# Spare products of the identity behind the first-pass scores in the opening of the second attention

**Trace summary.** How to read it: one execution, slowest core, us unless ns; L and a number is a source line. 1 busy time by engine, 2 the same in 40 slices (tenths; PEclk the granted TensorE clock), 3 DMA queues, 4 the chain that set the end, 5 groups by cost and what they waited for, 6 DMA issues and landing times. The chain is left out here.

```text
span 3264.5 us, 52288 instructions
## 1 busy us (share of the span) xinstructions
PE 3086.6 (95%) x18912; PEld 2496.1 (76%) x18912; DVE 2135.1 (65%) x5253; ACT 1571.9 (48%) x2551; POOL 76.1 (2%) x156
## 2 busy tenths in 40 slices
PE   6999999999998999989979999999999989999899
PEld 6999999987777444368879999999878764443687
DVE  5777777776765677454647777777766656773535
ACT  4555555553232576633335555555532325765322
POOL 0000000000001011000000000000000010110000
PEclk9999999999998699889989999999999986998899
DMA  1000000012420000032100000000124200000321
GB/s 55 20 20 19 19 19 19 20 49 62 115 81 20 1 1 1 1 120 76 61 26 20 20 19 19 19 19 20 51 68 117 71 20 1 1 2 1 104 68 55
DMA packets 119020, 122.66 MB, mean 38 GB/s; under 512 B 24640, under 2 KB 82752, under 8 KB 118848
## 3 DMA queue, kind: packets, MB, share of 16 engines
q1 hardware_dynamic: 118848, 120.39, 12.4%
HBM read 103.59 MB, written 16.78 MB: 37 GB/s over the span
## 5 line engine op out<-in xcount | busy, mean ns | idle before, releaser
L664 PE MATMUL heads0b_fill<-heads0b_w,xT_hi 128*128 128x384 f32 x1024 | 266.4, 341 | 11.7 <-DVE heads0b_w L938 11.7
L664 PE MATMUL heads0a_fill<-heads0a_w,xT_hi 128*128 128x384 f32 x1024 | 265.7, 340 | 1.0 <-DVE xT_lo L300 1.0
L703 PEld LDWEIGHTS heads0b_agg_ps<-heads0b_vn,heads0b_attn 128*128 128x128 f32 x2048 | 244.8, 193 | 14.8 <-DVE heads0b_attn L981 5.3
L703 PE MATMUL heads0b_agg_ps<-heads0b_vn,heads0b_attn 128*128 128x128 f32 x2048 | 251.1, 277 | 5.2 <-DVE heads0b_attn L981 2.9
L703 PEld LDWEIGHTS heads0a_agg_ps<-heads0a_vn,heads0a_attn 128*128 128x128 f32 x2048 | 244.2, 192 | 14.9 <-DVE heads0a_attn L981 5.3
L703 PE MATMUL heads0a_agg_ps<-heads0a_vn,heads0a_attn 128*128 128x128 f32 x2048 | 250.3, 277 | 5.2 <-DVE heads0a_attn L981 2.9
L981 DVE TENSOR_TENSOR heads0b_attn<-heads0b_aff 128x1024 f32<-128x1024 f32 x128 | 156.7, 1224 | 112.7 <-PE heads0b_agg_ps L703 67.9
L981 DVE TENSOR_TENSOR heads0a_attn<-heads0a_aff 128x1024 f32<-128x1024 f32 x128 | 156.8, 1225 | 111.6 <-PE heads0a_agg_ps L703 68.0
L664 PEld LDWEIGHTS heads0b_fill<-heads0b_w,xT_hi 128*128 128x128 f32 x1024 | 185.1, 190 | 13.5 <-DVE heads0b_w L938 12.1
L664 PEld LDWEIGHTS heads0a_fill<-heads0a_w,xT_hi 128*128 128x128 f32 x1024 | 184.2, 190 | 3.0 <-DVE xT_lo L300 1.2
L664 PE MATMUL heads0b_fill<-heads0b_w,xT_lo 128*128 128x384 f32 x512 | 172.8, 337 | 0.0
(11 more groups left out here) (536 smaller groups left out, 7408.3 us busy)
## 6 DMA issues: line engine op xcount, KB each, us to landing
heads0a_w_raw<-in_Wkv SPq DMA_DIRECT2D x15, 384.0 KB, 4.1
heads0b_w_raw<-in_Wkv SPq DMA_DIRECT2D x15, 384.0 KB, 4.0
gu0a_raw_gu<-in_gu_words SPq DMA_DIRECT2D x11, 512.0 KB, 4.9
gu0b_raw_gu<-in_gu_words SPq DMA_DIRECT2D x11, 512.0 KB, 4.7
out0a_wo_raw<-in_Wo SPq DMA_DIRECT2D x16, 256.0 KB, 4.1
out0b_wo_raw<-in_Wo SPq DMA_DIRECT2D x16, 256.0 KB, 4.1
heads0a_w_raw<-in_Wqg SPq DMA_DIRECT2D x15, 256.0 KB, 3.5
heads0b_w_raw<-in_Wqg SPq DMA_DIRECT2D x15, 256.0 KB, 3.4
```

Source lines behind the costliest of these rows:

```text
L664: mm = pe.matmul(out, xT[x][:, k, j * P:(j + 1) * P], w[y][:, k, :], start=(k == 0 and (x, y) == PAIRS[0]), stop=(k == KD - 1 and (x, y) = ...
L703: mm = pe.matmul(agg_ps[:, t, :], attn[j % 2][:, t * P:(t + 1) * P], vn[e][:, j, :], start=(j == 0 and t % HALF == 0), stop=(j == NT - 1), ...
```

**Old kernel.**

| | before |
|---|---|
| median of 3 runs | 3265.46 us (3264.46 to 3265.52) |
| the profiled execution | 3266.48 us, span 3264.5 us |
| mean granted clock of TensorE | 0.948 |
| TensorE busy | 3086.6 us (95%) |
| VectorE busy | 2135.1 us (65%) |
| ScalarE busy | 1571.9 us (48%) |

**Task.**

```python
q = (x @ Wq.T).reshape(b, s, G, GS, HD)      # G = 8 groups, GS = 4 heads each, HD = 16
k = (x @ Wk.T).reshape(b, s, G, HD)
v = (x @ Wv.T).reshape(b, s, G, HD)
scores = jnp.einsum('bqgjd,bkgd->bgjqk', q, k) / np.sqrt(HD)
scores = jnp.where(mask, -jnp.inf, scores)
w = jax.nn.softmax(scores, axis=-1)
ctx = jnp.einsum('bgjqk,bkgd->bqgjd', w, v).reshape(b, s, D)
```

**Change tried.** In the opening turn, from step 6 to step 23, each pair of pass-1 products is followed by 2 to 5 products of the 128x128 float32 identity with itself. They go into the first 128 columns of `sum_ps`, a bank that nobody reads before `weigh` starts it anew. The number is `used // 128 + 1`, with `used` the columns of the pair that count: 2, 3, 4 or 5 for 128, 256, 384 or 512. Over the 18 steps that makes 75 products for each sequence, 150 in all. They wait for nothing and signal nothing.

```diff
+def stir(pe, out, ident, n):
+
+    for _ in range(n):
+        pe.matmul(out, ident[:], ident[:], start=True, stop=True)
...
                 if g + 1 < G1 and (g >= 0 or n >= EARLY):
                     pass1(g + 1, n // NP1, n % NP1)
+                if g < 0 and n >= EARLY + 2:
+                    stir(pe, sum_ps[:, 0:P], ident, P1[n % NP1][3] // P + 1)
                 if g >= 0:
```

**Effect.** Run time stayed within half a per cent, up by 0.22%.

The changed kernel takes 3271.52 us as a median of 20 runs (3261.91 to 3281.78), beside 3264.99 us for 20 runs of the kernel before (3257.86 to 3268.84). The ratio is 1.0022, with a 95% interval of 1.0015 to 1.0028: slower, by 6.5 us between the medians. The runs of the changed kernel also spread over 20 us, against 11 us before. The profiled execution took 3271.38 us, with a span of 3269.4 us.

A forecast was written before the change was run, and what follows sets the result against it. VectorE's maxima and TensorE alternate in the opening; TensorE bounds turn 0's start. Opening some 6 us longer, turn 0 9 to 10 us shorter: net 3 to 4 us per sequence, 7 us in all, so 3258 us (3240 to 3285, 8 in 10).

The forecast's parts named there:

- Turn 0 then runs at full clock: Turn 0, after the opening: the clock raised in the opening holds, making turn 0 9 to 10 us shorter per sequence.
- a gain of turn 0 put at 9 to 10 us: Turn 0: a full clock in its first 31 us gives back 9.8 us in each sequence.
- the openings' growth beyond 6 us: Opening: spare products lengthen it some 6 us, about 4 us before the clock rises and 1 to 3 us afterwards.
- the clock would rise within about 8 us of the first spare product: Opening: clock rises within about 8 us, as it rose around 1038 us during dense full-array projections.
- a pair of 512 columns with its five spare products: Opening: VectorE takes 1.29 us for such a pair; five spare products alone take TensorE 1.2 us at full clock.
- a product at 0.244 us: Full-clock price from the first attention, 1024 products in 250 us; 75 are 18 us, about 37 us at half clock.
- the 31 us at half clock: First 31 us of turn 0, where TensorE bounds: half clock, 116 records per 20 us against 170 later.
- its way to the other side: Clock stays low through opening or falls as turn 0 starts: kernel ends near 3285 us; slower by over 0.2%, chance 0.33.

**Why the prediction was wrong.**

The prediction was 3258 us, 7 us faster than before. Measured were 3271.52 us beside 3264.99 us, 6.5 us slower. The main cause of the measured outcome: the 75 spare products lengthened each opening by 6 to 8 us of TensorE's own time (27.7 us became 36.0 and 33.8 us), and the high clock that they brought was worth at most 7.5 us in the turn behind it, and that only where it held. In the profile it held, but for 4 us, in the first sequence (turn 0 in 36.0 us, from 43.5) and fell in the second (43.0 us), which leaves 6.4 us of loss in the two.

The step that failed is "Turn 0 then runs at full clock", which the sum took for both sequences: it was so in the first only. The two sequences together were to take 7 us less and took 6.4 us more, a miss of 13.4 us. Of it 7.0 us are the fall of the clock in the second sequence, 4.0 us a gain of turn 0 put at 9 to 10 us in place of 7.5, twice, and 2.4 us the openings' growth beyond 6 us.

- That the clock would rise within about 8 us of the first spare product was nearly right: it rose after 9 and 4 us. That it was the products' work in the array, and neither their number nor TensorE's busy time, was shown by products of a 32x32 corner of the identity, as many and nearly as long: with TensorE busy for 100% of the opening the clock stayed at 0.50, and the kernel took 3314.85 us where the one before took 3260.99 us on that chip.
- That a pair of 512 columns with its five spare products would take TensorE longer than its maxima take VectorE was right (1.74 against 1.29 us), but its size was too low. The prediction put a product at 0.244 us and the opening's growth at 6 us, 4 us until the clock rose and 1 to 3 us after it. Measured were 0.26 us at full and 0.49 us at half clock, and 8.3 and 6.1 us of growth: 5.9 and 3.7 us up to step 11, and 2.4 us after it. With 14 more spare products in the gaps ahead of the opening, one sequence kept the full clock all through it, and the first part then grew by 1.7 us only, so that 4.2 us of the 5.9 are owed to the low clock.
- That turn 0 would give back 9 to 10 us was too much by 2 us. The prediction scaled the 31 us at half clock by 170 records in 20 us, taken from a later stretch. Turn 0 itself has 279 records in 35.96 us where the clock held, 155 in 20 us, and by that rate the same sum gives 31 x (1 - 116/155) = 7.8 us. With the clock at 1.00 through all of turn 0, in the kernel with 14 more products at its start, it took 36.0 us, that is 7.4 us less than 43.5.
- The prediction named a fall of the clock as turn 0 starts as its way to the other side, but kept it out of the sum. Six sequences were profiled with full-size spare products in the opening, a high clock at its end and none in turn 0: two of the changed kernel, two with more products in the gaps ahead of the opening, and two with 44 products in place of 75. The clock fell within turn 0 in all six, in one for 4 us only and in five for 20 to 34 us. In three of these it fell 3 us into turn 0 and stayed low for 27 us, and turn 0 took 43.0 to 43.1 us in place of 36.0. In the four sequences with 14 more products over turn 0's first seven steps it never fell. What TensorE did first differs: in the changed kernel's second sequence it was busy for 2.54 of turn 0's 3 us ahead of the fall, with the 14 products for 10.00 of its first 10 us. With the 14 products added to the changed kernel the ratio to the kernel before was 0.9998 (0.9988 to 1.0009) instead of 1.0022, each against the kernel before on its own chip. With the 14 products but none in the opening the clock was low as turn 0 started, and the kernel took 3268.70 us beside 3263.61 us before.

So the two errors of size took away the gain (7.5 us back for 6 to 8 us paid is nothing), and the fall of the clock made a loss of it. The wider spread of the changed kernel, 3261.91 to 3281.78 us, fits a clock that holds in none, one or both of the sequences, about 7 us apart. Each run's mean granted clock goes the same way: 0.961 to 0.965 in the eight runs under 3270 us, 0.956 to 0.960 in the twelve above. Since only one execution of it is profiled, that the difference lies in the two turns 0 is argued and not shown.

The Trainium skill, "TensorE: Matmul & The Clock Gate", section "What's actually happening", has it that "the default state is throttled, and activity releases the throttle", by how busy TensorE has been. This case agrees with the two levels and with a release by the full-size products; where activity is taken as the profile's busy time it differs, since 100% busy for some 50 us released nothing with the 32x32 products.

What stays open: why the clock fell for 27 us in one of the two sequences and for 4 us in the other, with the same instructions; and why, with the same products in the gaps, it was high ahead of all four openings and then stayed high through one, but fell some 3 us into the three others.

**What to carry to other kernels.**

Work that is added only to hold the clock has to be paid at the low clock until the clock rises, so price it at both levels, and against the slack of each step and not of the stretch: here 0.49 and 0.26 us a product, in steps with less room than 1.3 us. Then ask what the high clock is worth in the stretch behind it, from the same stretch and not from one with another mix, and whether that stretch begins thinly enough for the clock to fall again: here a fall in turn 0 cost 7 us, as much as the gain. A mean clock that goes up (0.948 to 0.959) says nothing of the time when part of the clocked work is spare.

**What the runs showed of the hardware that was not expected.**

- TensorE busy for 20.00 of 20.00 us, window after window, at a granted clock of 0.50, for the 50 us of the opening with 32x32 products; in the kernel before, 29.50 of 30.00 us busy at the start of turn 0, also at 0.50.
- Fewer spare products were dearer in the execution that was profiled: 44 took the opening from 27.7 to 40.7 and 38.0 us, with the clock low for all but 2 us of the first and 8 us of the second, where 75 took it to 36.0 and 33.8 us.
- Once the clock had fallen at turn 0's start, it came back only 27 us later, in three sequences of two kernels, although TensorE was busy for 28.26 of 29.00 us (2709 to 2738 us) and for 29.26 of 30.00 us (1084 to 1114 and 2712 to 2742 us) in the windows around.
- A float32 product of 128x128 by 128 columns is recorded as two, and takes 0.26 us at the full and 0.49 us at the half clock from start to start. One of 32x32 by 128 columns takes 0.45 us at the half clock (ten records in 2.27 us, 1063.00 to 1065.27 us): the small one saves next to nothing.

```profile
1063.00 2.33 PE L144 MATMUL heads0a_fill<-ident 32*32 32x128 f32 x10
1065.27 0.80 PE L1670 MATMUL heads0a_sim<-heads1a_kt,heads1a_qt 48*128 48x512 f32 x2
```
